# Cross-attention with a routed FFN on Trainium2: four moves in TensorE's and VectorE's order of work

**Trace summary.** How to read it: one execution, slowest core, us unless ns; L and a number is a source line. 1 busy time by engine, 2 the same in 40 slices (tenths; PEclk the granted TensorE clock), 3 DMA queues, 4 the chain that set the end, 5 groups by cost and what they waited for, 6 DMA issues and landing times.

```text
span 37.2 us, 751 instructions; the slowest of 8 cores (36.4 to 37.2 us)
## 1 busy us (share of the span) xinstructions
PE 33.0 (89%) x273; PEld 23.8 (64%) x273; DVE 21.5 (58%) x66; ACT 16.1 (43%) x50; POOL 8.8 (24%) x24
## 2 busy tenths in 40 slices
PE   1999999969999999999999969999999979999500
PEld 1333152254657556896659749999999959999300
DVE  0000631036099999999990352488885788895300
ACT  0780004000029999999990031895406594000000
POOL 4900055905877900000000006000000029100000
PEclk9999999999999999999999999999999999999999
DMA  0079767989798999970000000000000000000011
GB/s 0 20 194 283 65 151 191 311 272 328 290 384 290 300 346 337 309 309 28 0 18 0 0 0 0 0 0 26 0 0 0 0 0 0 0 0 0 0 41 29
DMA packets 1443, 4.21 MB, mean 113 GB/s; under 512 B 160, under 2 KB 1056, under 8 KB 1056
## 3 DMA queue, kind: packets, MB, share of 16 engines
q1 hardware_dynamic: 1296, 3.97, 37.2%
q10 hardware_dynamic: 144, 0.20, 1.7%
HBM read 4.10 MB, written 0.07 MB: 112 GB/s over the span
## 4 chain that ended last, share of the span: by engine, by line
PE 65%; DVE 24%; ACT 2%; issue 2%
PE s_ps L339 14%; DVE minus_top L540 12%; PE o_ps L440 10%; PE s_ps L422 10%; PE t_ps L414 10%; DVE probT L546 8%; PE o_ps L328 4%; PE t_ps L344 3%; PE s_ps L287 3%; PE s_ps L274 2%; ACT gate L509 2%; PE t_ps L350 1%; PE s_ps L390 1%; PE t_ps L405 1%; DVE v_wide L561 1%
## 5 line engine op out<-in xcount | busy, mean ns | idle before, releaser
L478 ACT ACTIVATE prob<-s_ps,minus_top 128x256 f32<-128x256 f32 x14 | 6.5, 508 | 4.6 <-DVE minus_top L540 4.6
L339 PE MATMUL s_ps<-const-bfloat16-1.0 128*32 128x512 bf16 x13 | 5.2, 568 | 0.8 <-PEq L715 0.8
L540 DVE TENSOR_REDUCE minus_top<-s_ps 128x2 f32<-128x512 f32 x7 | 4.4, 681 | 1.2 <-PE s_ps L287 1.2
L414 PE MATMUL t_ps<-x2T,wg_sb 128*128 128x128 f32 x34 | 4.5, 278 | 0.2 <-ACT gate L509 0.2
L414 PEld LDWEIGHTS t_ps<-x2T,wg_sb 128*128 128x128 f32 x34 | 4.1, 192 | 0.4 <-ACT gate L509 0.4
L440 PE MATMUL o_ps<-wd_sb,hid 128*128 128x128 f32 x34 | 4.0, 275 | 0.0
L422 PE MATMUL s_ps<-x1cT,wu_sb 128*128 128x128 f32 x32 | 3.9, 278 | 0.0
L339 PEld LDWEIGHTS s_ps<-const-bfloat16-1.0 128*32 128x32 bf16 x13 | 1.5, 128 | 3.7 <-issue 3.6
L440 PEld LDWEIGHTS o_ps<-wd_sb,hid 128*128 128x128 f32 x34 | 3.9, 192 | 0.0
L509 ACT ACTIVATE gate<-t_ps 128x512 f32<-128x512 f32 (+2 forms) x6 | 2.7, 472 | 2.6 <-PE t_ps L414 2.6
L422 PEld LDWEIGHTS s_ps<-x1cT,wu_sb 128*128 128x128 f32 x32 | 3.7, 192 | 0.0
(11 more groups left out here) (106 smaller groups left out, 49.0 us busy)
## 6 DMA issues: line engine op xcount, KB each, us to landing
wg_sb<-in_wgT SPq DMA_DIRECT2D x1, 1088.0 KB, 8.2
wu_sb<-in_wuT SPq DMA_DIRECT2D x1, 1088.0 KB, 11.3
wd_sb<-in_wdT SPq DMA_DIRECT2D x1, 1088.0 KB, 13.7
k_in<-in_kpack ACTq DMA_DIRECT2D x1, 192.0 KB, 3.5
v_in<-in_vpack SPq DMA_DIRECT2D x1, 144.0 KB, 4.8
q_in<-in_qpack SPq DMA_DIRECT2D x1, 130.0 KB, 3.3
mask_sb<-in_mask SPq DMA_DIRECT2D x1, 128.0 KB, 4.3
row_sb<-in_rows SPq DMA_DIRECT2D x1, 80.0 KB, 6.0
```

Of the source, the lines that this page charges most:

```text
L339: nc.tensor.matmul(bank[0:ROWS, :], ones[:, 0:ROWS], ones, start=True, stop=True, skip_group_check=True)
L414: last = nc.tensor.matmul(g_place(k)[:, i * P:(i + 1) * P], wg_sb[:, (first + i) * P:(first + i + 1) * P], x2T[:, :], start=True, stop=True)
L478: nc.scalar.activation(prob[:, u, i, :], s_place(u, i), ACT.Exp, bias=minus_top[:, h:h + 1], accum_out=z[:, r, slot:slot + 1]).then_inc(p_ ...
L540: nc.vector.tensor_reduce(minus_top[:, UH * u:UH * (u + 1)], s_bank(u).rearrange("q (i k) -> q i k", k=S), AX.X, ALU.max, negate=True).the ...
```

**Old kernel.**

- median of 3 runs: 39.32 us (39.32 to 39.51)
- the profiled execution: 39.24 us, of which the span from first to last instruction is 37.2 us
- spans of the cores: 36.4 to 37.2 us
- PE busy / PE weight loads: 89% / 64% of the span
- DVE / ACT / POOL busy: 58% / 43% / 24%
- chain that ended last: PE 65%, DVE 24%, ACT 2%

**Computes.**

```
x = x + attention(layernorm(x), ctx, ctx, mask, w_q, w_k, w_v, w_o, b_o)   # 16 heads of 8
x = x + ffn(layernorm(x))

attention: Q = q @ w_q.T, K = k @ w_k.T, V = v @ w_v.T, split in heads
           softmax(where(mask == 0, -1e9, Q K^T / sqrt(8))) V, joined, @ w_o.T + b_o
ffn:       scores = sigmoid(x @ gate_w.T)                 # 32 experts in 4 groups of 8
           best 2 groups by the sum of their 2 highest (scores + gate_bias), best 8 experts in them
           weights = scores of the 8 / their sum * 2.5
           sum over experts of weight * (silu(x Wg^T) * (x Wu^T)) Wd^T   # 64 hidden each
           + a shared expert of 128 hidden
```

**Modification.** Four edits, all in the order of work or in the place of a tile:

- the value products of unit 2 go ahead of `turn(6)`, so three units stand there instead of two, and five after `turn_sums()` instead of six;
- the matmul of `oT` that completes x1cT goes ahead of the one that completes x1; both waits stand ahead of the two;
- the gate product of the last group (5) goes into bank 0 of `s_ps` (the up values of group 1 stood there) instead of bank 1 of `t_ps`. It waits for `gu_ready` 1, that is for `by_up` of group 1, instead of `gate_ready` 4;
- on VectorE `by_up` of group 4 goes ahead of the wait for GpSimd and `by_weights` of group 3. The loop over groups 4 and 5 is written out.

```diff
@@ def build
         def g_place(k):
+            if k == NFG - 1:
+                return s_ps[:, 0, 0:FFN_GROUPS[k][1] * P]
             return t_ps[:, k % GATE_RING, 0:FFN_GROUPS[k][1] * P]
...
-            sum_values(0)
-            sum_values(1)
+            for u in range(3):
+                sum_values(u)
             turn(6)
             turn_last()
             turn_sums()
-            for u in range(2, UNITS):
+            for u in range(3, UNITS):
                 sum_values(u)
...
             nc.tensor.matmul(x1cT_place, xb_centred[:, :], ident, start=True, stop=False)
+            pe.wait_ge(wo_centred_ready, 1)
             pe.wait_ge(oT_ready, 1)
+            nc.tensor.matmul(x1cT_place, wo_centred[:, :], oT[:, :], start=False, stop=True).then_inc(x1cT_ps, 1)
             nc.tensor.matmul(m_ps[:, 0:D], oT[:, :], wo, start=False, stop=True).then_inc(proj_done, 1)
-            pe.wait_ge(wo_centred_ready, 1)
-            nc.tensor.matmul(x1cT_place, wo_centred[:, :], oT[:, :], start=False, stop=True).then_inc(x1cT_ps, 1)
...
-                if k >= GATE_RING:
+                if k == NFG - 1:
+                    pe.wait_ge(gu_ready, 1)
+                elif k >= GATE_RING:
                     pe.wait_ge(gate_ready, k - GATE_RING + 1)
...
             by_weights(1)
             by_weights(2)
+            by_up(gw_sb, 4, gu_ready)
             dve.wait_ge(pool_gu_ready, 1)
             by_weights(3)
-            for k in range(4, NFG):
-                by_up(gw_sb, k, gu_ready)
-                dve.wait_ge(gu_ready, k - 1)
-                by_weights(k)
+            dve.wait_ge(gu_ready, 3)
+            by_weights(4)
+            by_up(gw_sb, 5, gu_ready)
+            dve.wait_ge(gu_ready, 4)
+            by_weights(5)
```

**Estimate beforehand.** From the last value products on, the chain of waits was taken to lie almost wholly on TensorE. Terms -0.21 + 0.00 - 0.08 = -0.29 us gave 38.95 profiled, with 0.08 to the median 39.03 us; range 38.8 to 39.3.

**After the run.** Faster: a run takes 0.63% less time than it did.

The changed kernel takes 39.09 us (median of 22 runs, 38.77 to 39.32) against 39.31 of before in the same session: a ratio of 0.9937, with a 95% interval of 0.9915 to 0.9959. That is 0.22 us less, where 0.29 was forecast. A ratio leaves out single slow runs (one of 39.61 us of before in the session of e1_units, for instance), so it need not be the quotient of the medians beside it. The profiled execution took 39.19 us; its slowest core was core 0, with a span of 37.3 us.

A forecast was written before the change was run, and what follows sets the result against it.

The forecast's parts named there:

- the likeliest case: The forecast itself for the whole kernel: -0.29 us, a median of 39.03 us, chance 0.70.
- Value products of unit 2, -0.21: Behind the turned sums: eight of 48 loads leave at 26.5 ns each, -0.21 us.
- L390's row: Sign in the changed profile: this row stands 0.21 us nearer to the turned sums.
- The cover of 0.28 us: At the last turned head, which waits for ScalarE's last row sum: 0.21 us of added loads fit, 0.07 to spare.
- x1cT ahead of x1: Behind oT: x1cT 0.22 us earlier, x1 0.22 later, nearly all the gain lost to a new idle; 0.00.
- The wait ahead of L404: Before TensorE's turning of rstd2: a new idle of about 0.2 us, released by GpSimd.
- the shorter bound: Release from GpSimd to TensorE before the turning of rstd2: bounded by 0.05 us (a VectorE row) and 0.12.
- Last gate product, -0.08: Before the down products: of 0.46 us gained by the free bank, 0.38 becomes a wait for VectorE; -0.08 kept.
- Group 4's product, 0: On VectorE ahead of by_weights of group 3: worth 0 by itself, makes the last down products safe.
- Value products no gain: Rival at the value products: the eight loads only change places, -0.08 us in all, 39.24 us; chance 0.13.
- a fall of the clock: Rival for the whole kernel: the clock, chance 0.03, the whole chance given to slower.

The follow-up runs named there:

- e1_units: The kernel before with the first edit alone, value products of unit 2 ahead of turn 6: 39.24 against 39.29 us, ratio 0.9964.
- e4_parity: The kernel before with the value products behind the turned sums in the order of units 2, 4, 3, 5, 6, 7: 39.81 us, ratio 1.0121.
- f2_wait: The changed kernel with the wait for wo_centred moved from oT's wait to ahead of the matmul with xb: ratio 0.9946, stretch 17.74 us.
- f4_weights: The changed kernel with VectorE's by_weights of groups 1 and 4 earlier and down products ordered 0, 1, 2, 4, 3, 5: ratio 0.9874, stretch 17.40 us.
- f5_all: The changed kernel with f2_wait's wait, f4_weights' orders, rstd2 turned behind group 2's up product and x2T behind the router's first maxima: 39.08 us, ratio 0.9913.
- f6_two: f5_all with the first edit undone, units 0 and 1 ahead of turn 6: 39.16 us, ratio 0.9917.
- f1_pairs: The changed kernel with value products of units 0 to 3 ahead of turn 6 instead of 0 to 2: ratio 0.9991, stretch 17.95 us.
- f5_again: The same kernel as f5_all, run on another chip: 38.55 us, ratio 0.9784.

**Why the prediction came out as it did.**

The direction and nearly the size were right: -0.22 us against -0.29, inside the range, and the likeliest case. But the total came closer than its largest term did, and that is partly luck: that term fell 0.10 short and the total only 0.07. The difference is 0.01 from the second edit and the 0.02 that the single runs leave unassigned.

- *Value products of unit 2, -0.21.* Mis-sized: -0.11 alone, and not for the reason given. I took the 26.5 ns of a load in a row of 48 as the price of any load. It holds only for an even and an odd unit side by side (1.71 us for the 48 in e4_parity). With five units behind the turned sums one is left over, and the loads take 1.24 us instead of 1.06. What was saved is mostly the shorter time behind a lone last unit, 0.34 instead of 0.43 us; why that is shorter no run shows. L390's row (L392 in the change) came 0.03 nearer to the turned sums, not 0.21. The trace had a hint: each of these loads lasts 106 to 110 ns, so 26.5 means four at a time, and one unit has only two quarters.
- *The cover of 0.28 us.* It did not hold, as the eight loads cost 0.41. The last turned head came at about 18.71, some 0.08 later than before against the first load and 0.2 behind the last row sum. No harm came of it, since the turned sums wait for VectorE, as said; 0.15 us of idle were left there.
- *x1cT ahead of x1, 0.00.* The sum is right, 18.01 against 18.02 alone, but in part by luck. The wait ahead of L404 came, 0.19 us, released by GpSimd after 0.05 us, the shorter bound. Two things that I did not count offset each other. Two waits behind `oT` ahead of one matmul cost 0.06 (f2_wait), and the load behind a waiting turn starts 0.10 sooner, of which about half reaches the first gate product.
- *Last gate product, -0.08.* Right: 0.08 alone, with a wait for `by_weights` of group 1. In the forecast's count the bank opened 0.50 and the wait took 0.42, where I had 0.46 and 0.38. The 0.50 was the bank's and not yet the kernel's: 0.40 more came out only with other orders of VectorE and of the down products (f4_weights).
- *Group 4's product, 0.* Nothing speaks against it: the third edit alone shows no wait in the last down products. It was close, as forecast: `by_weights` of group 5 ends there at 34.07, and its down product is reached at 31.00 + 28 x 0.113 = 34.16. The fourth edit by itself was not run.
- *The rivals.* "Value products no gain" named the right term, though not its cause; the truth lies half way between it and the forecast. The chance of 0.03 for a fall of the clock was an estimate: no run shows a fall behind an idle. The change's two new idles, 0.19 us ahead of L404 and 0.35 us between down products 0 and 1, brought none in any kernel that has one of them or both (mean clocks of 0.994 or more in every run of these kernels). The clock fell in f5_all and f6_two, in f6_two's profile to 0.81, and behind a long row of work; what brings that fall stays open.

**What to carry to other kernels.**

Before a mean per instruction is used as a price, ask what runs beside it: here value products of two quarters of `o_ps` were cheap only next to those of the other two (26.5 ns a load, about 51 alone), so a move that breaks up a pair loses much of what it seems to gain. Standing next to one another was not enough: with unit 3's copy late, its 8 loads took 0.36 us (f1_pairs). No run here gained by moving a whole pair. When TensorE is freed from one wait, list the next thing it needs and who makes it; here the freed bank alone was worth 0.08 us, and 0.48 with a few lines of VectorE's and the down products' order. In a stretch that repeats to 0.02 us from core to core, measure edits there, and use the time of the whole run only to confirm.

**What was not expected of the hardware.**

- Value products of 32 columns: 26.5 ns a load with an even and an odd unit side by side, about 51 ns for a unit alone (0.41 us for 8), 1.71 us instead of 1.27 for the same 48 in another order.
- A second wait, already fulfilled, beside a late one ahead of the same matmul: 0.06 us on TensorE's path.
- A granted clock of 0.81 for the last 3 us of four cores in f6_two's profile: 17.77 instead of 17.30 us of the stretch. In the runs of f5_all and f6_two, which leave TensorE no idle from the up products on, pairs of cores had mean clocks of 0.97 to 0.98 on one chip; f5_again, the kernel of f5_all on another chip, kept 0.994 or more on every core.
